# An attention and FFN block on one core: its first five chunks reordered, with two banks for the keys

## The chip, the cores and the metric

The kernel runs on one core of one Trainium2 chip. Its time is device microseconds of that core for one execution, and the median of three runs of the kernel before is 1037.33 us.

## The reference

For a batch of 4, with 2048 tokens of 512 channels each (float32):

```python
mod = (silu(c) @ wmod).reshape(4, 6, 1, 512)            # sa, ca, ga, sb, cb, gb
ga, gb = (away from zero: magnitude at least 0.25)
h = layernorm(x) * (1 + ca) + sa
Q = elu(h @ Wq + bq) + 1;  K = elu(h @ Wk + bk) + 1;  v = h @ Wv + bv
KV = sum over tokens of K * v;  Ksum = sum over tokens of K
V = Q * KV / (Q * Ksum + 1e-6)
x = x + ga * gelu(V @ Wo + bo)
h = layernorm(x) * (1 + cb) + sb
x = x + gb * (mx_fp6(h) @ mx_fp6(weight).T + bias)      # blocks of 32, one scale each
```

The queries of a batch need the sums over all its keys, so a chunk's queries and its output come after the last key of its batch.

## The kernel before, in words

The tokens are cut into 16 chunks of 512 (`CT`), four of them to a batch (`CB`). Every product is made of three float32r matmuls, high × high, low × high and high × low, over four blocks of 128 channels: 12 matmuls of 128x512 for one block of 128 output columns. `kk(j, fb)` is such a product for the keys of chunk j and block fb, `vv(j, fb)` for the values, `qq(q, fb)` for the queries of chunk q. Keys, values and queries each have a PSUM bank (`kvq_ps[K_]`, `kvq_ps[V_]`, `kvq_ps[Q_]`; in the unshortened listings `kvq_ps0`, `kvq_ps1`, `kvq_ps2`). Two banks `ta_ps` take the transposes of the normalised x (`ta(j, kb)`), `tx_ps` other transposes, `o_ps` two banks of output products.

There is no scheduler: each engine has a list of steps written out by hand, which it works through in order, and each step waits on semaphores. Queries run four chunks behind the keys (`QLAG`), and the output and FFN of a chunk five behind (`BLAG`). Chunks 0 to 4 stand in the lists step by step, and from chunk 5 on a loop repeats one order; the last chunks are written out again. The steps around a key product:

- PE: `ta(j, 0..3)`, then `kk` and `vv` in turn. `kk(j, fb)` waits until `k_ok` says that the bank is read (`k_or_v`, L390), `vv` for `v_ok`.
- ACT: `h_high` (L717) writes the high part of h from `ta_ps`. `exp_k` (L726, 729, 731) makes Exp, Relu and Identity into `ek`, the one tile for it, once `v_of` of the block before is done. `exp_q` (L742, 745, 747) does this for the queries in `xr`, `delta_high` (L760, 762) and `newton_a`, `newton_b` (DVE L1418, L1426) the reciprocal. `wd_high` (L823) makes the high part of the FFN weight.
- DVE: `h_low` (L1359); `k_of` (L1368) adds the bias to the key in PSUM, takes the maximum with `ek` and sums; `v_of` (L1378) multiplies with the value's bank and sums. `stats_a(j + 1)` (L1339, L1343) and `norm_a(j + 1)` (L1351) normalise the next chunk of x; between them stands `rstd_a` on POOL (L1115, L1117). `q_of` (L1401), `minus_x` (L1411), `wd_low` (L1563), `weight_low` (L1432), `batch_sums` (L1385 to L1393), `x2_add` (L1453).
- POOL: `wd_scale(m, kb)` (L1158) multiplies the FFN weight of batch m by its gate row, into one of two halves of `wdt`, so each waits for the `wd_low` two before. `wd_high` and `wd_low` split it, and SP stores it (`store_wd`) for batches 3, 2 and 1; batch 0 stays.
- SP issues all loads and stores in one queue, in order, and waits there for each one's tile: `load_xa`, `spill` (h of a chunk to DRAM), `load_hq` (back for the queries), `load_xb` (x again for the residual).

At the start stand small pieces: `mod_row` and `late_row` (L486, four matmuls in full float32) make the modulation rows, `shift_rows` and `shift_columns` (L501 to L511) the biases that the shift `sa` adds to keys, values and queries: 8 matmuls into an `o_ps` bank, `shift_copy` on the DVE (L1525) to SBUF, four transposes into `tx_ps`, `shift_bias` on the DVE (L1533 to L1540). `ffn_weight(t)` (L1547 to L1558) quantises the FFN weight on the DVE, and `ffn_weight_columns` (L527) transposes it on the PE into `WD_BANKS`, from where ACT copies it (`wd_copy`, L816).

```python
return kvq_ps[Q_ if (j, fb) == (0, 1) else K_]          # k_bank(j, fb)
when(pe, (k_ok, v_ok)[which], KB * j + fb - (which == K_ and j == 0 and 0 < fb < 3))
when(pe, q_ok, KB * q + (fb if is_chunk(q + QLAG) else max(fb - 2, 0)))
```

## Time and profile before

| | |
|---|---|
| median of 3 runs | 1037.33 us (1036.98 to 1039.61) |
| the profiled execution | 1038.02 us, its span 1036.2 us |
| PE busy | 998.4 us, 96% |
| PEld (weight loads) | 799.5 us, 77% |
| DVE busy | 785.5 us, 76% |
| ACT busy | 591.4 us, 57% |
| POOL busy | 465.2 us, 45% |
| chain that ended last | PE 76%, DVE 10%, ACT 4%, issue 4%, DMA 3%, POOL 2% |

PE is the matmul part of TensorE, DVE is VectorE, ACT ScalarE, POOL GpSimd; SP issues the DMAs. Busy time is the time that instructions of an engine were in work; a matmul's end is modelled, so neighbouring ones overlap (0.39 us long, 0.23 us from start to start). The span is the stretch from the first to the last instruction. In a view of instructions in order of time, the bracket behind an instruction is its engine's idle time before it, with what ended that.

### The profile page before, as it was taken

The numbers are of one execution on the slowest core, as the hardware profiler recorded it, in microseconds if no ns is written. First come the engines' busy times: TensorE is split into PE (matmuls) and PEld (weight loads), VectorE is DVE, ScalarE is ACT, GpSimd is POOL, SyncE is SP. The second block draws the span as 40 slices with busy tenths as digits, with TensorE's granted clock in tenths as the row PEclk, the third lists the DMA queues.
The fourth block names the chain that finished last, engine by engine and source line by source line (L and its number), as shares of the span: only waits on it lengthen the run. The fifth ranks groups of instructions, "written<-read, shape, count | busy, mean of one in ns | idle before, by whom it ended". The sixth has DMA issues, their size and how long they took to land.

```text
span 1036.2 us, 13515 instructions
## 1 busy us (share of the span) xinstructions
PE 998.4 (96%) x4556; PEld 799.5 (77%) x4556; DVE 785.5 (76%) x1531; ACT 591.4 (57%) x972; POOL 465.2 (45%) x439
## 2 busy tenths in 40 slices
...
PEclk9999999999999999999999999999999999999999
...
GB/s 300 278 122 272 177 162 221 228 38 162 114 112 163 112 183 51 206 150 122 153 122 163 46 218 64 152 212 123 163 76 158 57 86 133 131 174 122 62 51 71
DMA packets 47348, 147.99 MB, mean 143 GB/s; under 512 B 4632, under 2 KB 4632, under 8 KB 37552
## 3 DMA queue, kind: packets, MB, share of 16 engines
...
## 4 chain that ended last, share of the span: by engine, by line
PE 76%; DVE 10%; ACT 4%; issue 4%; DMA 3%; POOL 2%; SPq 0%; ACTq 0%; DVEq 0%; POOLq 0%
PE kvq_ps L374 40%; PE o_ps L374 24%; PE ta_ps L374 3%; PE ta_ps L387 3%; DMA xa<-x 2%; PE o_ps L486 2%; PE tx_ps L465 2%; DVE h L1468 1%; DVE st6a L1339 1%; DVE hu_lo L1426 1%; DVE y L1495 1%; PE o_ps L455 1%; DVE amax L1475 1%; ACT xr L745 1%; ACT xr L742 1%
## 5 line engine op out<-in xcount | busy, mean ns | idle before, releaser
L374 PE MATMUL kvq_ps<-hu_hi,w_hi 128*128 128x512 f32 x512 | 203.8, 398 | 6.3 <-DVE ek L1378 4.1
L374 PE MATMUL kvq_ps<-hu_lo,w_hi 128*128 128x512 f32 x512 | 199.8, 390 | 0.0
L374 PE MATMUL kvq_ps<-hu_hi,w_lo 128*128 128x512 f32 x512 | 199.6, 390 | 0.0
L1123 POOL TENSOR_TENSOR g<-g,rows 128x512 f32<-128x512 f32 x52 | 72.8, 1408 | 262.6 <-ACT g L782 262.6
L374 PEld LDWEIGHTS kvq_ps<-hu_hi,w_hi 128*128 128x128 f32 x512 | 96.2, 188 | 30.3 <-DVE ek L1378 5.8
L374 PEld LDWEIGHTS kvq_ps<-hu_lo,w_hi 128*128 128x128 f32 x512 | 96.1, 188 | 20.6
L374 PEld LDWEIGHTS kvq_ps<-hu_hi,w_lo 128*128 128x128 f32 x512 | 96.3, 188 | 18.8
L1141 POOL TENSOR_TENSOR h<-y,s 128x512 f32<-128x512 fp8e4 x64 | 82.7, 1293 | 62.3 <-DVE y L1495 62.3
L1137 POOL TENSOR_TENSOR h<-h,rows 128x512 f32<-128x512 f32 x64 | 92.6, 1450 | 39.7 <-ACT h L791 39.7
L1468 DVE SCALAR_TENSOR_TENSOR h<-h,rsb,rows 128x512 f32<-128x512 f32 x64 | 86.3, 1349 | 25.8 <-POOL rsb L1131 25.0
L374 PE MATMUL o_ps<-wd_hi,xd_hi 128*128 128x512 f32 x256 | 103.2, 403 | 1.3 <-DVE xd_lo L1503 1.1
L374 PE MATMUL kvq_ps<-hq_hi,w_hi 128*128 128x512 f32 x256 | 101.6, 397 | 1.9 <-DVE xr L1401 1.9
L1401 DVE SCALAR_TENSOR_TENSOR xr<-kvq_ps,b_all,xr 128x512 f32<-128x512 f32 x64 | 48.0, 750 | 69.4 <-ACT xr L747 69.4
L374 PE MATMUL o_ps<-wd_lo,xd_hi 128*128 128x512 f32 x256 | 100.5, 393 | 0.0
L374 PE MATMUL o_ps<-wd_hi,xd_lo 128*128 128x512 f32 x256 | 100.3, 392 | 0.0
L374 PE MATMUL kvq_ps<-hq_lo,w_hi 128*128 128x512 f32 x256 | 100.0, 391 | 0.0
L374 PE MATMUL kvq_ps<-hq_hi,w_lo 128*128 128x512 f32 x256 | 99.8, 390 | 0.0
L742 ACT ACTIVATE xr<-kvq_ps,b_all 128x512 f32<-128x512 f32 x64 | 43.9, 686 | 85.3 <-PE kvq_ps L374 85.2
L726 ACT ACTIVATE ek<-kvq_ps,b_all 128x512 f32<-128x512 f32 x64 | 43.7, 683 | 64.3 <-PE kvq_ps L374 34.0
L1453 DVE SCALAR_TENSOR_TENSOR g<-g,misc 128x512 f32<-128x512 f32 x52 | 46.9, 902 | 37.1 <-POOL g L1123 36.9
L1150 POOL TENSOR_TENSOR g<-g,rows 128x512 f32<-128x512 f32 x52 | 73.2, 1408 | 0.0
L1368 DVE SCALAR_TENSOR_TENSOR ek<-kvq_ps,b_all,ek 128x512 f32<-128x512 f32 x64 | 47.9, 748 | 33.1 <-ACT ek L731 32.0
...
## 6 DMA issues: line engine op xcount, KB each, us to landing
xa<-x SPq DMA_DIRECT2D x16, 1024.0 KB, 6.6
h_spill<-hu_hi SPq DMA_DIRECT2D x16, 1024.0 KB, 7.5
h_spill<-hu_lo SPq DMA_DIRECT2D x16, 1024.0 KB, 9.7
hq_hi<-h_spill SPq DMA_DIRECT2D x16, 1024.0 KB, 5.3
hq_lo<-h_spill SPq DMA_DIRECT2D x16, 1024.0 KB, 7.6
...
```

What stands on the lines that cost most here:

```text
L374: last = pe.matmul(psum, a, b, start=start and m == 0, stop=stop and m == len(parts) - 1)
L387: last = pe.transpose(ta_ps[kb % 2][:, t * P:(t + 1) * P], xa[:, t, kb * P:(kb + 1) * P], ident[:, :])
L726: nc.scalar.activation(ek[:, :], k_bank(j, fb)[:, :], ACT.Exp, bias=b_all[:, j // CB, BK, fb:fb + 1]).then_inc(ke_ok, 1)
L742: nc.scalar.activation(xr[:, fb, :], q_bank(q, fb)[:, :], ACT.Exp, bias=b_all[:, q // CB, BQ, fb:fb + 1]).then_inc(qe_ok, 1)
L1123: nc.gpsimd.tensor_tensor(gt(b)[:, t, :], gt(b)[:, t, :], rows[:, GA, :], ALU.mult).then_inc(gg_ok, 1)
L1137: nc.gpsimd.tensor_tensor(h2[:, t, :], h2[:, t, :], rows[:, CB1, :], ALU.mult).then_inc(cb_ok, 1)
L1141: nc.gpsimd.tensor_tensor(h2[:, t, :].rearrange("p (b e) -> p b e", e=BLK), y8[:, t % 2, :].rearrange("p (b e) -> p b e", e=BLK), s64[:, t ...
L1150: nc.gpsimd.tensor_tensor(gt(b)[:, t, :], gt(b)[:, t, :], rows[:, GBB, :], ALU.add).then_inc(x2b_ok, 1)
L1368: nc.vector.scalar_tensor_tensor(out=ek[:, :], in0=k_bank(j, fb)[:, :], scalar=b_all[:, j // CB, BK1, fb:fb + 1], in1=ek[:, :], op0=ALU.ad ...
L1401: nc.vector.scalar_tensor_tensor(out=xr[:, fb, :], in0=q_bank(q, fb)[:, :], scalar=b_all[:, q // CB, BQ1, fb:fb + 1], in1=xr[:, fb, :], op ...
L1453: nc.vector.scalar_tensor_tensor(out=gt(b)[:, t, :], in0=gt(b)[:, t, :], scalar=1.0, in1=xb[:, t % 2, :], op0=ALU.mult, op1=ALU.add, accum ...
L1468: nc.vector.scalar_tensor_tensor(out=h2[:, t, :], in0=h2[:, t, :], scalar=rsb[:, t:t + 1], in1=rows[:, SB, :], op0=ALU.mult, op1=ALU.add). ...
```

## The change

Six things are changed, all but one of them within chunks 0 to 4:

1. In chunks 0 to 3 the keys use the key bank and the query bank in turn (even blocks, odd blocks), and `kk` waits for the key two before. `qq(0, 0)` waits for the last key of chunk 3, whose bank it takes. The fourth transpose of the FFN weight moves from the query bank to `ta_ps[1]`, and `ta(3, 1)` waits for its copy.
2. The transposed shift of the keys gets a bank of its own, `ta_ps[1]`; `shift_bias(K_)` no longer waits for the value's columns, and `exp_k(0, 0)` only for the key's bias. The value's `shift_copy` goes to `h2[:, 3]` instead of `ek`. `late_row(0)` comes ahead of `kk(0, 1)` and writes to `ta_ps[0]`, for which `ta(1, 0)` waits.
3. On the DVE `v_of(j, 3)` comes ahead of `stats_a(j + 2)`, and `k_of(j + 1, 0)` ahead of `norm_a`; `stats_a(5)` and `norm_a(5)` move back to behind `q_of(0, 2)` and `q_of(0, 3)`.
4. In chunk 4 `qq(0, 0)` is ahead of `kk(4, 0)`, and so on: each query group one place earlier.
5. The parts of the FFN weight (`wd_high`, `wd_low`) and of the output weight (`weight_high`, `weight_low`) are spread otherwise over chunks 3 and 4, and the gate row of batch 2 sits in `lt`, that of batch 1 in `misc[:, 1]`.
6. SP: `spill(4)` comes ahead of `store_wd(1)`, and in the loop `load_xb(b, 3)` ahead of `load_xa(j + 1)` and `spill(j)`.

```diff
-        WD_BANKS = [tx_ps, o_ps[0], o_ps[1], kvq_ps[Q_]]
+        WD_BANKS = [tx_ps, o_ps[0], o_ps[1], ta_ps[1]]
-        SAW_ROOM = (h2[:, 2], ek, h2[:, 3])
+        SAW_ROOM = (h2[:, 2], h2[:, 3], h2[:, 2])
+        SAWT_BANKS = [ta_ps[1], tx_ps, tx_ps]
+        SAW_COLS = [0, 2 * KB * NB, 4 * KB * NB]
+        ROW_BANKS = [ta_ps[0], o_ps[1], o_ps[0], o_ps[1]]
-        GB_ROOM = (h2[:, 3, :], lt[:, :], misc[:, 1, :], misc[:, 0, :])
+        GB_ROOM = (h2[:, 3, :], misc[:, 1, :], lt[:, :], misc[:, 0, :])
...
-            return kvq_ps[Q_ if (j, fb) == (0, 1) else K_]
+            return kvq_ps[Q_ if j < QLAG and fb % 2 else K_]
...
+            spill(4)
             store_wd(1)
...
-            spill(4)
             load_hq(1)
...
                 load_xb(b, 2)
+                load_xb(b, 3)
                 if j + 1 < NCH:
                     load_xa(j + 1)
                 spill(j)
-                load_xb(b, 3)
...
+                    if j == 1:
+                        pe.wait_ge(row_cp, 1)
+                        pe.wait_ge(bias_cp, 3)
                 when(pe, hlo_ok, KB * j + kb - 1)
+                if (j, kb) == (3, 1):
+                    pe.wait_ge(wd_cp, KB)
...
-                when(pe, (k_ok, v_ok)[which], KB * j + fb - (which == K_ and j == 0 and 0 < fb < 3))
+                when(pe, (k_ok, v_ok)[which], KB * j + fb - (which == K_ and j < QLAG))
...
+                if q == 0 and fb == 0:
+                    pe.wait_ge(k_ok, KB * QLAG)
...
-                pe.wait_ge(*((saw_cp, 1), (saw_cp, 2), (saw_cp, 3), (row_cp, 2))[m])
-                mod_row(o_ps[m % 2], room).then_inc(row_ok, 1)
+                pe.wait_ge(*((hlo_ok, 3), (saw_cp, 2), (saw_cp, 3), (row_cp, 2))[m])
+                mod_row(ROW_BANKS[m], room).then_inc(row_ok, 1)
...
             vv(0, 0)
+            shift_columns(K_)
             shift_rows(V_)
-            shift_columns(K_)
+            late_row(0)
             shift_columns(V_)
             kk(0, 1)
-            late_row(0)
...
-            act.wait_ge(bias_cp, 5)
+            act.wait_ge(bias_cp, 3)
             exp_k(0, 0)
...
-                dve.wait_ge(bias_ok, max(which, V_) + 1)
+                dve.wait_ge(bias_ok, which + 1)
...
+            exp_k(4, 3)
+            const_high(0)
             nc.scalar.preload_act_table_set(GELU_SET)
-            const_high(0)
```

What the written-out lists become is shown at three places. First the PE, where chunk 3 ends and chunk 4 begins; of each product the first of its 12 matmuls is shown (`kvq_ps0` the key bank, 1 the value bank, 2 the query bank, `hq_hi` a query). Before, from kk(3, 3) to qq(0, 0):

```order
L374 MATMUL kvq_ps0<-hu_hi,w_hi 128x512
...
L374 MATMUL kvq_ps1<-hu_hi,w_hi 128x512
...
L374 MATMUL kvq_ps0<-hu_hi,w_hi 128x512
...
L374 MATMUL kvq_ps1<-hu_hi,w_hi 128x512
...
L374 MATMUL kvq_ps2<-hq_hi,w_hi 128x512
```

And in the change:

```order
L377 MATMUL kvq_ps2<-hu_hi,w_hi 128x512
...
L377 MATMUL kvq_ps1<-hu_hi,w_hi 128x512
...
L377 MATMUL kvq_ps2<-hq_hi,w_hi 128x512
...
L377 MATMUL kvq_ps0<-hu_hi,w_hi 128x512
...
L377 MATMUL kvq_ps1<-hu_hi,w_hi 128x512
...
L377 MATMUL kvq_ps2<-hq_hi,w_hi 128x512
```

The last key of chunk 3 is in the query bank, the first query group follows it after one value product, and the second one comes two products after that.

Second the DVE, where chunk 2 ends and chunk 3 begins: k_of(2, 3), then v_of(2, 3) (`kv_acc`), stats_a(4) and norm_a(4). Before:

```order
L1368 SCALAR_TENSOR_TENSOR ek,k_acc<-kvq_ps,b_all,ek 128x512
L1339 BN_STATS st6a<-xa 128x6 x4
L1343 BN_AGGR mva<-st6a 128x2 x4
L1378 SCALAR_TENSOR_TENSOR ek,kv_acc<-kvq_ps,b_all,ek 128x512
L1351 TENSOR_SCALAR xa<-xa,mva,rsa 128x512 x4
L1368 SCALAR_TENSOR_TENSOR ek,k_acc<-kvq_ps,b_all,ek 128x512
```

And in the change:

```order
L1378 SCALAR_TENSOR_TENSOR ek,k_acc<-kvq_ps,b_all,ek 128x512
L1388 SCALAR_TENSOR_TENSOR ek,kv_acc<-kvq_ps,b_all,ek 128x512
L1349 BN_STATS st6a<-xa 128x6 x4
L1353 BN_AGGR mva<-st6a 128x2 x4
L1378 SCALAR_TENSOR_TENSOR ek,k_acc<-kvq_ps,b_all,ek 128x512
L1361 TENSOR_SCALAR xa<-xa,mva,rsa 128x512 x4
L1388 SCALAR_TENSOR_TENSOR ek,kv_acc<-kvq_ps,b_all,ek 128x512
```

v_of(2, 3) moves ahead of the statistics, and k_of(3, 0) ahead of the normalisation, which now stands in front of v_of(3, 0).

Third the DVE in the second half of chunk 4, from q_of(0, 2) to norm_a(5), which exists only in the change in this form:

```order
L1411 SCALAR_TENSOR_TENSOR xr<-kvq_ps,b_all,xr 128x512
L1421 TENSOR_SCALAR xr<-xr,nkse 128x512
L1349 BN_STATS st6a<-xa 128x6 x4
L1353 BN_AGGR mva<-st6a 128x2 x4
L1573 TENSOR_TENSOR wd_lo<-misc,wd_hi 128x512
L1378 SCALAR_TENSOR_TENSOR ek,k_acc<-kvq_ps,b_all,ek 128x512
L1428 SCALAR_TENSOR_TENSOR xr<-xr,hu_hi 128x512
L1436 SCALAR_TENSOR_TENSOR hu_lo<-xr,hu_hi 128x512
L1573 TENSOR_TENSOR wd_lo<-misc,wd_hi 128x512
L1388 SCALAR_TENSOR_TENSOR ek,kv_acc<-kvq_ps,b_all,ek 128x512
L1411 SCALAR_TENSOR_TENSOR xr<-kvq_ps,b_all,xr 128x512
L1421 TENSOR_SCALAR xr<-xr,nkse 128x512
```

Directly behind these rows comes norm_a(5) (L1361, four instructions). Before, the statistics stood ahead of v_of(3, 3), and norm_a(5) ahead of k_of(4, 0).

## Rows read from the trace of the kernel before

**Rows 1.** Windows, one loop: length, busy (count) of PE, PEld, DVE, ACT, POOL; clock, DMA share, GB/s.
```profile
246.00:305.00 59.00, 59.00 (x278) 48.95 (x277) 44.48 (x88) 35.08 (x59) 27.69 (x26) 1.00 0.35 125
```

**Rows 2.** Waits of the PE, 0 to 190 us: total, times, longest.
```profile
PE kvq_ps L374 <- DVE ek L1378: 4.1, 4, 1.3
PE kvq_ps L374 <- DVE ek L1368: 1.1, 5, 0.4
PE kvq_ps L374 <- DVE xr L1401: 1.1, 3, 0.6
```

**Rows 3.** PE in order of time, chunk 0: start, us, instruction [idle before <- releaser].
```profile
22.27 0.50 PE L374 MATMUL kvq_ps<-hu_hi,w_hi 128*128 128x512 f32 x1
...
32.57 0.41 PE L511 MATMUL tx_ps<-ident,h 8*128 8x8 f32 x4 [0.85 <-DVE h L1525]
33.17 0.41 PE L511 MATMUL tx_ps<-ident,ek 8*128 8x8 f32 x4 [0.19 <-DVE ek L1525]
33.51 0.50 PE L374 MATMUL kvq_ps<-hu_hi,w_hi 128*128 128x512 f32 x1
...
36.45 3.60 PE L486 MATMUL o_ps<-wof,st 128*4 128x512 f32 x8
...
42.88 1.03 PE L387 MATMUL ta_ps<-ident,xa 128*128 128x128 f32 x8
```

**Rows 4.** PE in order of time, chunk 3: kk(2,3), kk(3,0), vv(3,0), kk(3,1), ta(4,0).
```profile
116.31 0.48 PE L374 MATMUL kvq_ps<-hu_hi,w_hi 128*128 128x512 f32 x1
...
122.19 0.50 PE L374 MATMUL kvq_ps<-hu_hi,w_hi 128*128 128x512 f32 x1 [0.18 <-DVE ek L1368]
...
126.58 0.50 PE L374 MATMUL kvq_ps<-hu_hi,w_hi 128*128 128x512 f32 x1 [1.34 <-DVE ek L1378]
...
130.01 0.50 PE L374 MATMUL kvq_ps<-hu_hi,w_hi 128*128 128x512 f32 x1 [0.40 <-DVE ek L1368]
...
135.58 1.04 PE L387 MATMUL ta_ps<-ident,xa 128*128 128x128 f32 x8
```

**Rows 5.** The chain in order of time, attn(0, 0): start, length, what.
```profile
187.01 2.72 PE o_ps L374 x12
```

**Rows 6.** DVE in order of time, end of chunk 2: stats_a(4), v_of(2, 3), norm_a(4).
```profile
123.00 2.47 DVE L1339 BATCH_NORM_STATS2 st6a<-xa 128x6 f32<-128x512 f32 x4 [0.87 <-DMA xa<-x]
...
125.80 0.72 DVE L1378 SCALAR_TENSOR_TENSOR ek<-kvq_ps,b_all,ek 128x512 f32<-128x512 f32 x1
...
127.36 1.92 DVE L1351 TENSOR_SCALAR xa<-xa,mva,rsa 128x512 f32<-128x512 f32 x4 [0.83 <-POOL rsa L1117]
```

**Rows 7.** ACT and DVE in order of time: exp_k(3, 2) and its k_of.
```profile
139.42 0.69 ACT L726 ACTIVATE ek<-kvq_ps,b_all 128x512 f32<-128x512 f32 x1 [1.93 <-PE kvq_ps L374]
...
141.48 0.75 DVE L1368 SCALAR_TENSOR_TENSOR ek<-kvq_ps,b_all,ek 128x512 f32<-128x512 f32 x1 [3.01 <-ACT ek L731]
```

**Rows 8.** DVE groups, 142.9 to 187 us: busy us, mean ns, idle before.
```profile
L1418 DVE SCALAR_TENSOR_TENSOR xr<-xr,hu_hi 128x512 f32<-128x512 f32 x4 | 3.9, 977 | 2.4 <-ACT hu_hi L762 2.4
```

**Rows 9.** DVE and POOL in order of time: a newton_a and a wd_scale together.
```profile
169.00 1.83 DVE L1418 SCALAR_TENSOR_TENSOR xr<-xr,hu_hi 128x512 f32<-128x512 f32 x1 [0.18 <-ACT hu_hi L762]
...
168.99 1.29 POOL L1158 TENSOR_TENSOR misc<-g,h 128x512 f32<-128x512 f32 x1 [7.49 <-DVE wd_lo L1563]
```

**Rows 10.** DMA issues up to 250 us: KB each, median us to landing.
```profile
ffn_columns<-wd_lo SPq DMA_DIRECT2D x3, 1024.0 KB, 7.0
```

**Rows 11.** SP in order of time, one loop: load_xa.
```profile
252.87 0.38 SPq L211 DMA_DIRECT2D xa<-x  x1
```

**Rows 12.** DVE in order of time, the same loop: x2_add(b, 1) and stats_a.
```profile
254.54 0.68 DVE L1453 SCALAR_TENSOR_TENSOR g<-g,misc 128x512 f32<-128x512 f32 x1
...
282.13 2.46 DVE L1339 BATCH_NORM_STATS2 st6a<-xa 128x6 f32<-128x512 f32 x4
```

**Rows 13.** The page, granted TensorE clock in 40 slices of the span, in tenths.
```profile
PEclk9999999999999999999999999999999999999999
```

**Rows 14.** PE in order of time: the first mod_row.
```profile
9.60 6.48 PE L486 MATMUL o_ps<-wof,st 128*4 128x512 f32 x8 [9.60 <-DMA wof<-wmod]
```

More of the change, by code:

```diff
@@ L509, in shift_columns @@
                 for ob in range(KB):
-                    col = 2 * KB * NB + (which * KB + ob) * 2 * NB
-                    last = pe.transpose(tx_ps[:, col:col + 2 * NB], SAW_ROOM[which][0:2 * NB, ob * P:(ob + 1) * P],
+                    col = SAW_COLS[which] + ob * 2 * NB
+                    last = pe.transpose(SAWT_BANKS[which][:, col:col + 2 * NB], SAW_ROOM[which][0:2 * NB, ob * P:(ob + 1) * P],
                                         ident[0:2 * NB, 0:2 * NB])
@@ L604, in _ @@
             vv(3, 3)
+            qq(0, 0)
             kk(4, 0)
             vv(4, 0)
-            qq(0, 0)
+            qq(0, 1)
             kk(4, 1)
-            qq(0, 1)
             vv(4, 1)
@@ L871, in _ @@
             wd_high(2, 1)
+            exp_k(3, 1)
             wd_high(2, 2)
-            exp_k(3, 1)
             wd_high(2, 3)
@@ L1618, in _ @@
             w_low(V_)
+            shift_copy(K_)
+            shift_bias(K_, BK, BK1, 0)
             stats_a(1)
-            shift_copy(K_)
             shift_copy(V_)
-            shift_bias(K_, BK, BK1, 0)
             shift_bias(V_, BV, None, 3)
+            k_of(0, 0)
+            row_in(0)
+            v_of(0, 0)
             norm_a(1)
-            k_of(0, 0)
-            v_of(0, 0)
             k_of(0, 1)
@@ L1631, in _ @@
             h_low(1, 1)
-            row_in(0)
             k_of(0, 2)
@@ L1638, in _ @@
             k_of(0, 3)
+            v_of(0, 3)
             stats_a(2)
-            v_of(0, 3)
+            k_of(1, 0)
             norm_a(2)
-            k_of(1, 0)
-            ffn_weight(0)
             shift_copy(Q_)
             v_of(1, 0)
+            ffn_weight(0)
+            k_of(1, 1)
+            v_of(1, 1)
             away_from_zero(GA, 0)
@@ L1648, in _ @@
             ffn_weight(1)
-            k_of(1, 1)
             away_from_zero(GB, 1)
-            v_of(1, 1)
+            h_low(2, 0)
             row_in(2)
-            h_low(2, 0)
             ffn_weight(2)
@@ L1658, in _ @@
             ffn_weight(3)
-            row_in(3)
-            bias_row()
             h_low(2, 2)
@@ L1663, in _ @@
             k_of(1, 3)
+            v_of(1, 3)
+            row_in(3)
+            bias_row()
             stats_a(3)
-            v_of(1, 3)
+            k_of(2, 0)
             norm_a(3)
-            k_of(2, 0)
             v_of(2, 0)
@@ L1681, in _ @@
             k_of(2, 3)
+            v_of(2, 3)
             stats_a(4)
-            v_of(2, 3)
+            k_of(3, 0)
             norm_a(4)
-            k_of(3, 0)
+            v_of(3, 0)
             wd_low(2, 0)
-            v_of(3, 0)
             wd_low(2, 1)
+            k_of(3, 1)
+            v_of(3, 1)
             wd_low(2, 2)
-            k_of(3, 1)
-            wd_low(2, 3)
-            v_of(3, 1)
             h_low(4, 0)
             h_low(4, 1)
+            wd_low(2, 3)
             k_of(3, 2)
```

78 lines of the change are left out of this document (39 added, 39 removed).

## The prediction

> **What bounds the kernel now.** I read four views in this order. First the windows view: in a whole loop of the steady part the PE is busy for 59.00 of 59.00 us while the DVE works 44.48 [rows 1]. There the PE alone sets the pace, and no chunk can start earlier than the PE reaches it. Second, the PE's waits up to 190 us, the part that the change rewrites [rows 2]. Beside the first load, which stays, they are 4.1 us in four waits for L1378 (v_of, which empties the value bank), 1.1 in five for L1368 (k_of, which empties the key bank), 1.1 in three for L1401 (q_of, the query bank); to these come 0.85 us at the key shift's columns and 0.19 at the value's [rows 3]. Third, the starts of the PE's products in chunk 3 [rows 4]. A product of 12 matmuls takes 2.72 us when nothing holds it [rows 5], but vv(3,0) starts 4.39 us after kk(3,0), and kk(3,1) 3.43 us after that. Fourth, the DVE beside it, for what stands in front of the late instruction [rows 6, 7].
>
> Because the PE is full from 187 us on, a microsecond taken from its waits ahead of that arrives undiminished at the end. The whole question is how many of them go, and what comes in their place. The later waits, past 780 us, belong to the last chunks and are not touched.
>
> **What a wait costs.** A wait costs more than the idle time that the view names, since the pipeline drains and fills again: from kk(3,0) to vv(3,0) 4.39 − 2.72 = 1.67 us for an idle of 1.34, and the product that ends at 135.58 took 0.13 more than two times 2.72 with its partner [rows 4, 5]. I take 0.3 us beyond the idle for each. The twelve waits on k_of, v_of and q_of cost 4.1 + 1.1 + 1.1 + 12 × 0.3 = **9.9 us**.
>
> **Part 1, keys on two banks.** In chunks 0 to 3 a key product now waits for the key two before it. Exp, Relu and Identity need 2.06 us from the first's start to k_of's (139.42 to 141.48) and k_of 0.75 [rows 7], together 2.8 against the 2.72 of the value product that stands between two keys: hence idles of 0.18 at each kk(j,0) and 0.40 at kk(3,1) [rows 4]. With a second bank there are 5.4 us more. These waits go, with one exception: qq(0,0) now follows vv(3,3) on the very bank that kk(3,3) left, and waits for its k_of as kk(4,0) did before: 0.2 + 0.3 = 0.5 us stay. The fourth FFN transpose must leave that bank; it takes the second transpose bank, which is free by then, as kk(2,0) has already waited for its last reader: nothing.
>
> **Part 2, v_of ahead of stats_a.** The long waits have one cause: stats_a(j+1) stands on the DVE between k_of and v_of, itself waits 0.87 us for xa, and works 2.47 + 0.3; only then comes v_of at 125.80 [rows 6]. The diff puts v_of first. stats_a loses nothing, since its transposes come 8 us later. That removes the v_of waits in chunks 1 to 4. But k_of(j,0) and norm_a now stand in front of v_of(j,0). For chunk 3 (times of the changed kernel, here and below, are replayed: the new order on each engine, each instruction as soon as its engine and its releaser are done, by durations of before; the PE is 5 us ahead by then): xa(4) lands about 118 instead of 123.0, v_of(2,3) ends then, stats_a to 120.9, k_of(3,0) to 122.9, norm_a (1.92 [rows 6]) to 124.8, v_of to 125.5, and vv(3,1) could start at 125.4. I charge 0.5 us there. In chunk 2 the FFN transposes (1.75 us) stand in between, and in chunk 1 the mod_row and shift_rows(Q): nothing.
>
> **Part 3, the front of chunk 0.** From kk(0,0) at 22.27 to the end of vv(0,1) at 42.88 it is 20.61 us [rows 3]. The work in it is 4 products at 2.72, two shift_rows of 8 matmuls (8 × 0.23 = 1.8 each), two columns (0.34, from 33.17 to 33.51) and a mod_row (3.6): 18.8, and 0.5 for refills behind the transposes (kk(0,1), from 33.51 to 36.45, takes 2.94). The key's columns now have a bank that nothing else uses and stand behind vv(0,0), and the mod_row covers the value's shift_copy, behind stats_a. That leaves 19.3: **1.3 us** gained. v_of(0,0) ends at 38.8 by the replay, behind shift_bias(V), k_of and row_in, just when vv(0,1) wants its bank: no slack.
>
> **Part 4, queries one group ahead.** qq(0,1) to qq(0,3) each have two products more ahead of them, 5.4 us, where exp_q and q_of need 2.06 + 0.75 behind the group. The three waits (and their refills, in the 9.9) go.
>
> **Part 5, what is late next.** The DVE must now finish in chunk 4 what the PE does in less time, and stats_a(5) and norm_a(5), which stood around v_of(3,3) and were in good time, are moved behind q_of(0,2) and q_of(0,3). From the end of qq(0,2) the DVE queue reads: q_of, minus_x, stats_a(5), wd_low, k_of, newton_a, newton_b, wd_low, v_of, q_of, minus_x, norm_a(5). Ten of these are single instructions of at most 0.75 us [rows 7], taken at 0.64 on average: 6.4. With 2.8 for stats_a and 1.9 for norm_a that is 11.1, behind 2.2 for exp_q: 13.3. The PE has four products and const_row (8 × 0.23) in that time: 12.7. So ta(5,0) waits 0.6 us for xn, and 0.3 of refill.
> On top, wd_scale(0,2) on POOL falls on newton_a(0,2). The trace shows that pair once: newton_a took 1.83 us, where the other three of its group took 0.69 ((3.9 − 1.83) / 3), as wd_scale began 0.01 before it [rows 8, 9]. I take that 1.15 once on this path. The Trainium skill (SBUF — State Buffer, Who interferes with whom) says that a DVE instruction with two SBUF inputs fully blocks behind a GpSimd instruction that reads SBUF; this row agrees (1.14 lost of 1.29). Were all six wd_scale of this stretch to land so on the path, that rule would take 6 × 1.29 = 7.7 us, nearly the gain.
> ta(5,0) in sum: 0.6 + 0.3 + 1.1 = **2.0 us**.
>
> **Part 6, queues.** SP: store_wd(1) is issued when wd_low(1,3) is done, about 155, lands a median 7.0 us later [rows 10] and is wanted by wd_high(0,0) on ACT at 163: 0.8 of slack, with exp_k(4,2) behind it. spill(4) goes ahead of it and of the x loads: h_high(5,0) no longer depends on it. In the loop, load_xb(b,3) passes load_xa and spill; it waits for x2_add(b,1), which ends at 255.2, so load_xa goes out 2.7 us after its 252.87 and is wanted by stats_a at 282.1 [rows 11, 12]: nothing. The GELU table load moves behind const_high, where ACT waits for products anyway. const_low ends about 179.2, attn(0,0) wants it at 180.8.
>
> **Sum.** 9.9 + 1.3 = 11.2 us of waits in the front; 0.5 + 0.5 + 2.0 stay or come; and for four places with under 1 us of slack (vv(0,1), ta(2,3), vv(2,1), kk(4,3)) I charge 0.1 each. 11.2 − 3.4 = **7.8 us** gained. The profiled execution took 1038.02 (span 1036.2), so 1030.2; the median of the three runs is 0.69 lower, 1037.33, and on it the forecast is **1029.5 us**. Its bounds: with only the 0.5 of qq(0,0) left, 10.7 gained, 1026.6; with chunk 4 two microseconds worse than replayed, 5.5 gained, 1031.8.
>
> **Rival A: DVE and ACT bound chunk 4** (0.14). Each step there waits for the other engine, in fixed orders, and my slacks (0.6 at kk(4,3), 0.8 at the store) are sums of a dozen durations. If the store lands 4 us behind its median, exp_k(4,2) slips 3.2 us and k_of and kk(4,3) with it. Then 3 to 5.5 are gained: 1032 to 1034.3. For it: the DVE queue of part 5 is already longer than the PE's work beside it. Against: what is late there delays the PE once, since each bank has products of slack elsewhere.
>
> **Rival B: two banks don't help** (0.05). There is one ek tile, so exp_k must wait for the v_of before it; if that chain, not the bank, sets the pace, the PE stalls one product later. The chain is 2.06 + 0.75 + 0.75 = 3.6 us a pair [rows 7] against 5.44 of PE, so it bites only where the DVE puts 1.8 us more between (chunk 1, with the FFN weight and the gates). If it did in all four chunks, k_of waits and their refills stay (1.1 + 5 × 0.3) and half of the v_of ones (2.7): some 2.5 gained, 1034.8, within what counts as no change.
>
> **Rival C: slower through the loop's load queue** (0.02). In every loop load_xa(j+1) and spill(j) now stand behind a wait on x2_add(b,1). Once that passes 275 us in the loop shown, xa, a megabyte as the store is [rows 10], is late for stats_a at 282.1, and lateness comes back each loop: 1 us in each of ten loops gives −7.8 + 10, 1039.5. Against it: it ends about 255.2, twenty microseconds early [rows 12].
>
> **Rival D: the TensorE clock** (0.02). The granted clock was full in all the front, through idles of 1.34 us between products, that is the 2.4 GHz level [rows 4, 13]. Only the first mod_row, after 9.6 us of idleness, took 6.48 us where the later took 3.60 [rows 3, 14]. One chunk of eight products (21.8 us) at that ratio of 1.8 would add 17: 1047. The change makes idles shorter and fewer, which speaks against it. The Trainium skill (TensorE: Matmul & The Clock Gate, A second HAM failure mode: psum-queue depth-cycling) tells of a kernel that cycled through PSUM banks, idled briefly between groups and lost its full clock by it; by that rule two key banks would be a risk, and no row here shows such a fall.
>
> **How the numbers follow.** A change of under 0.3%, 3.1 us, is about what this measurement can't tell from none. The forecast case (5.5 to 10.7 gained) has 0.77, A 0.14, B 0.05, C and D 0.04. Faster: 0.77 and most of A, 0.89. Same: B and the rest of A, 0.07. Slower: 0.04. The range takes the forecast's upper gain, 1026.5, and reaches over A to 1034.0.
>
> **What would show it.** Right: no wait on L1378's or L1368's successor longer than 0.5 us before chunk 4, attn(0,0) starting near 179 instead of 187.0 [rows 5], a wait of ta(5,0) for xa's norm of 0.5 to 2 us as the longest new one, loops of 59.0 us as before. Wrong: waits in chunk 4 of over 3 us in sum (A), in the first chunks of kk or vv for more than 2 us (B), any PE idle between 190 and 770 us (C), a granted clock below 1.0 in the front (D).

## The result, and the profile after

The changed kernel takes 1027.99 us (median of 4, 1027.66 to 1028.78), beside 1038.47 for the kernel before (median of 4, measured together with it): a ratio of 0.990 with a 95% interval of 0.989 to 0.991, 10.5 us faster. The forecast was 1029.5 within 1026.5 to 1034.0. The profiled execution took 1027.66 us, span 1025.9; before, 1038.02 and 1036.2.

The PE's waits from 20 to 185 us (total, times, longest); before they were [rows 2]:

```profile
PE ta_ps L395 <- DVE xa L1361: 1.5, 1, 1.5
PE kvq_ps L377 <- DVE ek L1388: 0.4, 1, 0.4
PE kvq_ps L377 <- DVE ek L1378: 0.3, 1, 0.3
```

Of 7.3 us of idleness (6.3 in twelve waits and 1.04 at the columns), 2.2 is left, in three waits. The lines of the new kernel are k_of L1378, v_of L1388, norm_a L1361. In order of time, the PE of the changed kernel at the places of [rows 3 to 5]: kk(0,0), the columns of K and V, kk(0,1), ta(1,0), then vv(3,1), qq(0,0), ta(5,0) and last the matmul that adds the row `crow` to attn(0,0):

```profile
22.18 0.50 PE L377 MATMUL kvq_ps<-hu_hi,w_hi 128*128 128x512 f32 x1
...
29.70 0.41 PE L521 MATMUL ta_ps<-ident,h 8*128 8x8 f32 x4
...
35.51 0.41 PE L521 MATMUL tx_ps<-ident,h 8*128 8x8 f32 x4
35.85 0.50 PE L377 MATMUL kvq_ps<-hu_hi,w_hi 128*128 128x512 f32 x1
...
41.45 1.03 PE L395 MATMUL ta_ps<-ident,xa 128*128 128x128 f32 x8
...
125.23 0.50 PE L377 MATMUL kvq_ps<-hu_hi,w_hi 128*128 128x512 f32 x1 [0.39 <-DVE ek L1388]
...
141.23 0.47 PE L377 MATMUL kvq_ps<-hq_hi,w_hi 128*128 128x512 f32 x1 [0.28 <-DVE ek L1378]
...
174.69 1.09 PE L395 MATMUL ta_ps<-ident,xa 128*128 128x128 f32 x8 [1.48 <-DVE xa L1361]
...
181.10 0.39 PE L465 MATMUL o_ps<-crow,sel 128*128 128x512 f32 x1
```

That matmul comes behind the twelve of attn(0,0); it lies at 181.10, before at 189.56. I use it as the end of the front. The lead grows where the forecast put it: 1.43 us at ta(1,0), 3.22 at ta(2,0), 5.32 at ta(3,0), 7.48 at ta(4,0), 8.51 at ta(5,0), 8.46 here. Then it stays at 8.4 to 8.6 up to 836 us, and at 873 it is 10.15. From 190 to 780 us the PE is full in both. So the front gave 8.5 us, and 1.7 came from somewhere else. The windows view shows where. Its columns are the window, the busy time of PE, PEld, DVE, ACT and POOL, the granted clock, the DMA share and GB/s. Before:

```profile
860.00:880.00 20.00, 18.11 (x73) 14.46 (x73) 16.77 (x29) 10.07 (x18) 12.86 (x11) 0.91 0.51 170
```

After:

```profile
860.00:880.00 20.00, 19.92 (x89) 16.46 (x90) 12.78 (x24) 8.97 (x16) 15.15 (x14) 1.00 0.60 198
```

In the profile of before the granted clock fell in this stretch, in that of after it did not, though both PEs idle 1.89 us for the same instruction ahead of it. 20 × 0.09 = 1.8 us is the missing piece. Whether it belongs to the change was the first question for the runs.

### The profile page after: what moved, and what is told of

It reads as the page before. It is cut to its first block, busy times and chain, and to the rows that moved or that the text cites. A ratio compares the mean times of both kernels' runs of the same rounds, so it can differ in the third digit from the quotient of the medians.

```text
span 1025.9 us, 13520 instructions
## 1 busy us (share of the span) xinstructions
PE 993.4 (97%) x4556; PEld 798.8 (78%) x4556; DVE 784.4 (76%) x1531; ACT 590.7 (58%) x972; POOL 465.0 (45%) x439
## 4 chain that ended last, share of the span: by engine, by line
PE 79%; DVE 9%; issue 4%; ACT 4%; POOL 2%; DMA 2%; SPq 0%; ACTq 0%; DVEq 0%; POOLq 0%
PE kvq_ps L377 42%; PE o_ps L377 24%; PE ta_ps L395 3%; PE ta_ps L377 3%; PE tx_ps L475 2%; PE o_ps L496 2%; DVE h L1478 1%; DVE hu_lo L1436 1%; DVE y L1505 1%; PE o_ps L465 1%; DVE amax L1485 1%; DMA wof<-wmod 1%; ACT xr L755 1%; ACT xr L752 1%; DMA xa<-x 1%
## 5 line engine op out<-in xcount | busy, mean ns | idle before, releaser
L1478 DVE SCALAR_TENSOR_TENSOR h<-h,rsb,rows 128x512 f32<-128x512 f32 x64 | 81.9, 1281 | 23.9 <-POOL rsb L1141 21.6
L1463 DVE SCALAR_TENSOR_TENSOR g<-g,misc 128x512 f32<-128x512 f32 x52 | 49.8, 959 | 34.9 <-POOL g L1133 34.9
L1378 DVE SCALAR_TENSOR_TENSOR ek<-kvq_ps,b_all,ek 128x512 f32<-128x512 f32 x64 | 47.8, 747 | 31.5 <-ACT ek L741 30.4
```

Source lines behind the costliest of these rows:

```text
L1378: nc.vector.scalar_tensor_tensor(out=ek[:, :], in0=k_bank(j, fb)[:, :], scalar=b_all[:, j // CB, BK1, fb:fb + 1], in1=ek[:, :], op0=ALU.ad ...
L1463: nc.vector.scalar_tensor_tensor(out=gt(b)[:, t, :], in0=gt(b)[:, t, :], scalar=1.0, in1=xb[:, t % 2, :], op0=ALU.mult, op1=ALU.add, accum ...
L1478: nc.vector.scalar_tensor_tensor(out=h2[:, t, :], in0=h2[:, t, :], scalar=rsb[:, t:t + 1], in1=rows[:, SB, :], op0=ALU.mult, op1=ALU.add). ...
```

## The experiments

Each kernel is given by its difference from the changed kernel or from the one before. The kernel before, measured beside the runs, has medians of 1037.77 us (beside e1_vof, e2_banks, e12_both and e9_tail), 1039.23 (beside c0_after, e3_onebank, e4_queue and e5_stats) and 1038.58 (beside the rest). Three numbers of each profile carry the argument: the **stretch** from kk(0,0) to the row matmul of attn(0,0), how often the granted clock fell in it (a short stretch at a lower clock, counted once each), and the **rest** from there to the end of the span. One table for all:

| kernel | kk(0,0) at | row of attn(0,0) at | stretch | clock falls in it, near | rest | falls in 855 to 875 | median of all runs |
|---|---|---|---|---|---|---|---|
| before | 22.27 | 189.56 | 167.29 | none | 846.6 | yes | 1038.47 |
| before, again (b0_before) | 21.47 | 189.89 | 168.42 | 33 | 845.0 | no | 1038.61 |
| before, v_of early (e1_vof) | 21.44 | 191.22 | 169.78 | 33, 130 | 846.4 | yes | 1038.04 |
| before, two banks (e2_banks) | 21.38 | 192.19 | 170.81 | 33, 130 | 844.7 | no | 1038.32 |
| before, both (e12_both) | 21.22 | 186.87 | 165.65 | 33 | 846.7 | yes | 1035.29 |
| changed | 22.18 | 181.10 | 158.92 | none | 844.8 | no | 1027.99 |
| changed, again (c0_after) | 22.23 | 181.15 | 158.92 | none | 845.0 | no | 1027.92 |
| one key bank (e3_onebank) | 22.02 | 182.25 | 160.23 | none | 846.5 | yes | 1028.32 |
| old load order (e4_queue) | 22.10 | 180.94 | 158.84 | none | 844.3 | no | 1028.31 |
| old chunk 4 (e9_tail) | 20.72 | 182.80 | 162.08 | 142 | 846.6 | yes | 1031.61 |
| stats_a(3) early (e14_chunk2) | 20.64 | 182.10 | 161.46 | none | 846.5 | yes | 1031.76 |
| stats_a(5) moved (e5_stats) | 21.33 | 179.56 | 158.23 | none | 846.5 | yes | 1027.08 |
| and norm_a(5) (e6_norm5) | 21.87 | 178.78 | 156.91 | none | 845.1 | no | 1025.06 |
| and norm_a(4) (e8_both) | 21.02 | 177.63 | 156.61 | none | 845.0 | no | 1024.84 |

The profiles part cleanly by the fall near 865 us: the rest is 846.4 to 846.7 with it, 844.3 to 845.1 without. All of these profiles have another fall between 1005 and 1025 us.

### Is the gain the front's, and does part 1 hold?

**c0_after**, the changed kernel once more:

> The changed kernel once more, as the yardstick for the three runs beside it. In the first pair of profiles the start of attn(0,0) lies 8.46 us ahead and the end 10.36 us; the other 1.7 us come between 836 and 873 us, where the kernel before ran at a granted clock of 0.94 and 0.89. Theory 'front': only the 8.5 us belong to the change, the rest is how the clock happened to fall, so over five rounds the gain is 8 to 9.5 us (ratio 0.991 to 0.992) and attn(0,0) again starts near 181.1. Rival 'all of it': the loop's load order or the earlier start gives the other 1.7 us in every run: 10 to 10.5 us, ratio 0.990.

1027.92 (1027.83 to 1028.91), ratio 0.989 with 0.988 to 0.991: the gain is again over 10 us, while the stretch is shorter by 8.4 and no more. Neither theory as written: the front is worth 8.4, and yet the medians differ by more, each time.

The granted clock is on record for every execution, not only for the profiled ones, as a mean over the span. One fall takes 0.0016 to 0.0017 of it (the profiled changed kernel has one in its span, and 0.998). Of 61 executions of the kernel before, beside the runs and in b0_before, and of the changed kernel's eight (its own four and c0_after):

| mean granted clock | before: executions, median | changed: executions, median |
|---|---|---|
| 1.000 | 3, 1036.12 us | none |
| 0.998 | 17, 1036.83 us | 4, 1027.87 us |
| 0.997 | 6, 1037.70 us | 4, 1028.47 us |
| 0.995 or 0.996 | 35, 1039.11 us | none |

At equal clock the changed kernel is 9.0 us (0.998) and 9.2 us (0.997) faster. More than half of the executions of before ran at 0.995 and none of the changed kernel's did, which accounts for the other 1.5 us between the medians.

**e4_queue**:

```diff
-                load_xb(b, 3)
                 if j + 1 < NCH:
                     load_xa(j + 1)
                 spill(j)
+                load_xb(b, 3)
```

> The changed kernel with the loop's load queue in the order of before: load_xb(b,3) behind load_xa and spill. Theory 'front' (part 6, the reorder costs and brings nothing): within 0.5 us of the changed kernel. Rival 'all of it': the earlier xb tile is what brings the 1.7 us beyond the front, so this is 1.5 to 2 us slower than the changed kernel, with the lead over before back at 8.5 us at the end.

1028.31 against 1027.92 beside it, and the rest is 844.3, the shortest of all. The load order brings nothing and costs nothing. That leaves the clock for the 1.7 us, as the table above has it.

**e3_onebank**:

```diff
-            return kvq_ps[Q_ if j < QLAG and fb % 2 else K_]
+            return kvq_ps[Q_ if (j, fb) == (0, 1) else K_]
...
-                when(pe, (k_ok, v_ok)[which], KB * j + fb - (which == K_ and j < QLAG))
+                when(pe, (k_ok, v_ok)[which], KB * j + fb - (which == K_ and j == 0 and 0 < fb < 3))
```

> The changed kernel with the keys of chunks 1 to 3 back on one bank (chunk 0 keeps its second bank for kk(0,1) as before). Theory 'waits add up' (my part 1): a key product waits for exp and k_of of the key before it, 2.8 us against the 2.72 of the value product between them, at kk(1,0), kk(2,0), kk(3,0) some 0.18, at kk(3,1) 0.4 and more where norm_a now stands ahead of v_of, and 0.3 of refill each: 2 to 3 us slower than the changed kernel, waits of keys for k_of of 1 to 1.5 us in the profile. Rival B (the one ek tile sets the pace, not the bank): no more than 0.5 us slower, the waits only change their name.

Between the two theories: the stretch is 1.3 us longer. Keys wait 0.18 to 0.19 at four places (kk(1,0), kk(2,0), kk(3,0), kk(3,1)), 0.74 where the kernel before had 0.95: kk(3,1) waits 0.18 instead of 0.40, because k_of(3,0) now stands ahead of norm_a(4). vv(3,1)'s wait goes in exchange. DVE (k_of(3,0), norm_a(4)), then kk(3,1) on the PE of e3_onebank:

```profile
122.82 0.75 DVE L1378 SCALAR_TENSOR_TENSOR ek<-kvq_ps,b_all,ek 128x512 f32<-128x512 f32 x1 [0.94 <-ACT ek L741]
...
123.50 1.91 DVE L1361 TENSOR_SCALAR xa<-xa,mva,rsa 128x512 f32<-128x512 f32 x4
...
123.63 0.50 PE L377 MATMUL kvq_ps<-hu_hi,w_hi 128*128 128x512 f32 x1 [0.18 <-DVE ek L1378]
```

By the stretch part 1 is worth 1.3 us here, not 2.1. By the times it is worth less: the median is 0.4 us above that of c0_after, inside the range that the forecast gave to rival B, and the median of four executions each can't decide between the two.

**e5_stats** is told below, with the better version.

### Parts 1 and 2 each alone, and chunk 4

**e1_vof**, from the kernel before, the same move for each j = 0 to 3, written once:

```diff
-            stats_a(j + 2)
             v_of(j, 3)
+            stats_a(j + 2)
```

> The kernel before with one part of the change alone: v_of(0..3, 3) ahead of stats_a(2..5) on the DVE (part 2). Judged by the start of attn(0,0), 189.56 in before, since the end also carries a clock dip of some 1.7 us near 860 us that comes in some executions. Theory 'waits add up': the four waits of vv(j,0) for v_of go, 4.05 us of idleness and 4 times 0.3, 5.2 us in all: attn(0,0) near 184.3. Rival 'the parts need each other': stats_a and norm_a now both stand ahead of k_of(j+1,0), which on one key bank holds kk(j+1,1); 1 to 1.4 us come back as key waits in chunks 3 and 4, whose xa lands late, and only 2.5 to 4 us are gained: attn(0,0) at 185.5 to 187.

**e2_banks**, from the kernel before: the edits of k_bank, WD_BANKS, of the key's wait and of the waits at ta(3,1) and qq(0,0) alone.

> The kernel before with the two key banks alone (part 1). Theory 'waits add up': the waits of keys for k_of in chunks 1 to 3 go, 0.95 us of idleness and 4 times 0.3, 2.1 us: attn(0,0) near 187.4 instead of 189.56. Rival 'they hide behind the value's wait': kk(j,0) starts earlier, but vv(j,0) waits for v_of behind stats_a, whose time the DVE and the DMA set, so its wait grows by what kk(j,0)'s lost; only kk(3,1)'s 0.4 + 0.3 is gained, attn(0,0) near 188.9, and the v_of waits grow from 4.1 to 4.6 us or more.

**e12_both**, from the kernel before, the edits of both:

> The kernel before with both: v_of ahead of stats_a, and two key banks. Theory 'waits add up': 5.2 + 2.1 = 7.3 us, attn(0,0) near 182.3. Rival 'the parts need each other': each alone gives less than its waits, together more than their sum, since the second key bank takes what stats_a and norm_a put ahead of k_of: 6.5 to 7.3 together against 2.5 to 4 and 0.7 alone. A third outcome, 'one ek tile' (rival B of the prediction): both together bring no more than v_of's part alone.

Alone, neither part makes the kernel faster: ratios of 1.0006 (0.9994 to 1.0018) and 1.0007 (0.9998 to 1.0016). Both together give 0.997 (0.996 to 0.998). The waits say why. e2_banks, the PE's waits up to 192 us (v_of is its L1382):

```profile
PE kvq_ps L374 <- DVE ek L1382: 6.3, 4, 2.3
```

The key waits are gone but one, and the value's grew from 4.1 to 6.3: each key starts earlier, and the value behind it waits for the same v_of at the same time. In e1_vof it is the reverse: one wait of 0.3 for v_of is left, and those for k_of (L1368) grew from 1.1 to 3.6, the longest 2.00 at kk(3,1), where there was 0.40 [rows 4]. The DVE of e1_vof ahead of it, and then the PE's line:

```profile
122.57 2.47 DVE L1339 BATCH_NORM_STATS2 st6a<-xa 128x6 f32<-128x512 f32 x4
125.08 0.38 DVE L1343 BATCH_NORM_AGGREGATE mva<-st6a 128x2 f32<-128x6 f32 x4
126.93 1.92 DVE L1351 TENSOR_SCALAR xa<-xa,mva,rsa 128x512 f32<-128x512 f32 x4 [1.47 <-POOL rsa L1117]
128.76 0.75 DVE L1368 SCALAR_TENSOR_TENSOR ek<-kvq_ps,b_all,ek 128x512 f32<-128x512 f32 x1
...
129.57 0.72 PE L374 MATMUL kvq_ps<-hu_hi,w_hi 128*128 128x512 f32 x1 [2.00 <-DVE ek L1368]
```

Between the statistics and norm_a the DVE stands idle for 1.47 us until POOL has the reciprocal root. With v_of moved away nothing fills that hole, and k_of(3,0) comes behind it and behind norm_a. The change puts k_of(j + 1, 0) exactly there. That this order, more than the second bank, is what takes the wait away shows in e3_onebank: one key bank, v_of early and k_of ahead of norm_a, and kk(3,1) waits 0.18 instead of the 2.00 of e1_vof (e3_onebank has parts 3 to 6 as well). With both parts but without that order, e12_both still waits 1.32 at vv(3,1), since norm_a stands ahead of k_of. It also waits 1.02 at the query shift's columns, for shift_copy(Q_) behind norm_a(2) and ffn_weight(0); the changed kernel has no wait there. The changed kernel's DVE list puts ffn_weight(0) behind shift_copy(Q_) and v_of(1, 0), and k_of(1, 1) and v_of(1, 1) ahead of ffn_weight(1), moves in chunk 1 that the list of changes does not name and no step of the prediction priced. Counting out 1.6 us for each fall of the clock (below), the stretch is 166.6 for v_of alone, 167.6 for the banks alone, 164.0 for both: gains of 0.7, −0.3 and 3.2. Against b0_before, which fell at 33 us like the three, the gains are 0.2, −0.8 and 2.8, nearer to the medians (e12_both is 2.5 us below the kernel before, e1_vof 0.3 and e2_banks 0.6 above it). The rival "the parts need each other" is right in kind, and even its numbers were too high: 2.5 to 4 for v_of alone and 6.5 to 7.3 for both are missed.

**e9_tail**, the lists of chunk 4 as before, from behind kk(3,3) and vv(3,3) on the PE, from behind h_high(4,3) and h_low(4,3) on ACT and DVE, and rstd_a(5) ahead of wd_scale(0,0) on POOL:

> The changed kernel with chunk 4 as before: queries one group later again, stats_a(5) and norm_a(5) around v_of(3,3), the FFN weight parts and rstd_a(5) at their old places (parts 4 and 5). From ta(4,2) to attn(0,0) before took 47.61 us, the changed kernel 46.63. Theory 'parts 4 and 5 are worth their waits': the stretch is back at 47.6, with three waits for q_of of 1.1 in sum, and the kernel is 1.0 us slower than the changed one, attn(0,0) near 182.1. Rival 'chunk 4's rewrite gives nothing by itself': with v_of(3,3) early and two key banks the old order has no longer a wait in it, and the stretch stays at 46.6 or under.

The three waits for q_of are back (0.26 each), but the stretch is 3.2 us longer, not 1.0, some 1.6 of it a fall of the clock, and the median is 3.7 above that of c0_after. The longest wait is a new one, 2.19 at kk(4,0) for k_of(3,3). ACT of e9_tail:

```profile
137.41 1.15 ACT L833 ACTIVATE wd_hi<-misc 128x512 fp32r<-128x512 f32 x2 [2.88 <-DMA ffn_columns<-wd_lo]
138.47 0.67 ACT L736 ACTIVATE ek<-kvq_ps,b_all 128x512 f32<-128x512 f32 x1
```

wd_high(1,0) waits for the store of the part before, issued at 130.59, and exp_k(3,3) is queued behind it. In the kernel before this store was issued 6.3 us later and the PE was 9.3 us later (ta(4,2) at 141.95 instead of 132.63), and ACT did not wait. So by the trace it is the move of wd_high(1, ·) to behind exp_k(3,3) and exp_q(0,0), which the prediction gave no price, that lets the lead through; e9_tail undoes all of parts 4 and 5, and no run undoes this move alone.

### The clock, and a better order

**b0_before**, the kernel before once more:

> The kernel before once more, for a second profile of it. Theory 'a wait is idleness and 0.3': attn(0,0) again starts 167.3 us behind kk(0,0), granted clock full up to 190 us. Rival 'a wait also lets the clock fall': the clock falls behind one or more of its waits (31 us, 99 us, 126 us), so the stretch takes 1.6 or 3.2 us more, and that is where a gain of 10 us instead of 8.5 comes from; 25 executions of it ranged from 1035.69 to 1039.63.

**e14_chunk2**:

```diff
+            stats_a(3)
             v_of(1, 3)
             row_in(3)
             bias_row()
-            stats_a(3)
```

> The changed kernel with part 2 undone in one chunk: stats_a(3) ahead of v_of(1,3) again. Theory 'a wait is idleness and 0.3': vv(2,0) waits 1.7 to 2.1 us for v_of, kk(0,0) to attn(0,0) takes 2.0 to 2.4 us more, and every execution is so much slower. Rival 'a wait also lets the clock fall': three of the four profiles of the last call (the kernel before with one or both parts) show a granted clock of 0.75 right behind the idle second at 31 us, and clocks of 0.66 to 0.70 behind idles of 2 us, each worth some 1.6 us, where the changed kernel has none before 190 us. Then some executions, or the profile's, are 3.5 to 4 us slower and the times scatter in two groups 1.6 us apart.

The second profile of the kernel before has a fall where the first had none. Windows of the first profile:

```profile
30.00:35.00 5.00, 3.96 (x22) 2.33 (x21) 4.29 (x15) 0.34 (x1) 1.28 (x2) 1.00 1.04 380
35.00:40.00 5.00, 5.00 (x16) 1.57 (x14) 3.09 (x8) 4.87 (x7) 0.00 (x0) 1.00 0.77 320
```

and of the second, b0_before:

```profile
30.00:35.00 5.00, 3.64 (x20) 2.40 (x18) 4.29 (x15) 0.77 (x2) 1.28 (x2) 0.92 1.06 406
35.00:40.00 5.00, 5.00 (x13) 2.00 (x12) 2.63 (x7) 4.88 (x6) 0.00 (x0) 0.74 0.58 239
```

The same fall in e1_vof, in the PE's order of time, kk(0,1) and the mod_row behind it:

```profile
32.05 0.41 PE L511 MATMUL tx_ps<-ident,h 8*128 8x8 f32 x4 [1.14 <-DVE h L1525]
...
32.99 0.50 PE L374 MATMUL kvq_ps<-hu_hi,w_hi 128*128 128x512 f32 x1
33.33 0.40 PE L374 MATMUL kvq_ps<-hu_hi,w_lo 128*128 128x512 f32 x1
...
34.82 0.63 PE L374 MATMUL kvq_ps<-hu_hi,w_hi 128*128 128x512 f32 x1
35.25 0.63 PE L374 MATMUL kvq_ps<-hu_hi,w_lo 128*128 128x512 f32 x1
...
37.52 3.60 PE L486 MATMUL o_ps<-wof,st 128*4 128x512 f32 x8
```

Behind an idle of 1.14 us the matmuls start 0.43 us apart instead of 0.23, that is at the lower of the two levels, 1.2 instead of 2.4 GHz, and kk(0,1) takes 4.53 us instead of 2.94 [rows 3]: 1.6 us for one fall. The Trainium skill (TensorE: Matmul & The Clock Gate, A second HAM failure mode: psum-queue depth-cycling) tells of a PE that lost its full clock by short idles between groups of matmuls; this case agrees as to the idles. The page's kernel cycled through PSUM banks as it idled; here the falls stand in kernels with one key bank (b0_before, e1_vof) as in kernels with two (e2_banks, e12_both), and the changed kernel with two has none up to 190 us. So two key banks without the idles brought no fall.

An idle does not always bring one. Of the five profiles that have the idle near 32 us (0.85 to 1.24: the kernel before twice, e1_vof, e2_banks, e12_both) four fell there and the first did not; behind 2.00 and 2.31 us near 130 us both e1_vof and e2_banks fell, but behind 2.03 us near 100 us e2_banks did not, nor did any profile behind the 1.3 to 1.5 us at vv(1,0), vv(2,0), vv(3,0), vv(3,1) or ta(5,0); behind 2.48 us in e14_chunk2 nothing fell in the profiled execution, but its six runs spread from 1026.88 to 1034.21, where c0_after's lie within 1.1 us, and their mean clocks from 1.000 down to 0.995. Its median is 3.8 us above that of c0_after, for a stretch 2.5 longer. The six show neither two groups 1.6 us apart nor one common delay. Of the five profiles with the idle near 32 us, the one where the clock stayed full starts kk(0,0) at 22.27, the four others between 21.2 and 21.5. What decides this I cannot say.

So the rival is borne out in kind: a wait costs its idleness, 0.3 us, and in some executions up to 1.6 us for the clock. The twelve runs of b0_before lie at 1036.68 to 1036.79 (three, at 0.996 to 0.998 of the clock) and at 1038.28 to 1039.28 (nine, all at 0.995). But the fall near 33 us does not by itself make the difference: the profiled execution has it and is the fastest of the twelve. Its stretch is 1.13 us longer than the first profile's, not 1.6, as the wait at vv(2,0) behind the fall is 0.65 instead of 1.32. Its kk(0,0) had started 0.80 earlier, so the row of attn(0,0) came only 0.33 later, and the whole execution is 1.3 us shorter, with no fall near 865 us.

**e5_stats**:

```diff
             batch_sums(0)
+            stats_a(5)
             q_of(0, 0)
...
-            stats_a(5)
```

> The changed kernel with stats_a(5) moved from behind minus_x(0,2) to behind batch_sums(0), where the DVE sits idle for 3.39 us until exp_q(0,0) is done; xa(5) is issued at 135.53 and lands 7.8 us later, about 143.3. Theory 'the DVE queue of chunk 4 holds ta(5,0)' (my part 5): the 2.85 us leave the queue in front of norm_a(5), the wait of 1.48 us at ta(5,0) goes with its refill, attn(0,0) starts 1.5 to 1.8 us earlier, and as much arrives at the end: 1.5 to 1.8 us faster than the changed kernel. Rival 'ACT and POOL hold the chain' (exp_q, delta_high and wd_scale set the pace of chunk 4, the DVE only follows): norm_a(5) starts hardly earlier or its place is taken by a wait at kk(4,3) or vv(4,3); under 0.5 us gained.

0.7 us, in the stretch (158.23) and at ta(5,0), whose wait is 0.80 instead of 1.48: nearer to the rival. norm_a(5) still stands behind q_of(0,3), and that waits for exp_q(0,3). DVE of e5_stats:

```profile
169.99 0.75 DVE L1411 SCALAR_TENSOR_TENSOR xr<-kvq_ps,b_all,xr 128x512 f32<-128x512 f32 x1 [0.79 <-ACT xr L757]
170.77 0.49 DVE L1421 TENSOR_SCALAR xr<-xr,nkse 128x512 f32<-128x512 f32 x1
171.17 1.91 DVE L1361 TENSOR_SCALAR xa<-xa,mva,rsa 128x512 f32<-128x512 f32 x4
```

**e6_norm5** and **e8_both**, on top of it:

```diff
             k_of(4, 2)
+            norm_a(5)
             newton_a(0, 2)
...
             minus_x(0, 3)
-            norm_a(5)
```

and in e8_both also `v_of(3, 0)` ahead of `norm_a(4)`.

> The same without the move of norm_a(4). Theory: the 0.36 at vv(3,1) stays with its refill, kk(0,0) to attn(0,0) takes 157.2 us, 1.7 faster than the changed kernel and 0.6 slower than with the third move. Rival: norm_a(4) moved or not makes no difference, since v_of(3,1) then waits for something else.

> The changed kernel with three moves on the DVE: stats_a(5) behind batch_sums(0), norm_a(5) behind k_of(4,2) instead of behind minus_x(0,3), and norm_a(4) behind v_of(3,0) instead of ahead of it. Theory 'the wait of ta(5,0) is a matter of the order alone': norm_a(5) no longer waits for q_of(0,3), the waits of 1.48 at ta(5,0) and 0.36 at vv(3,1) go with their refills (some 0.3 each), only the 0.28 at qq(0,0) stays, and kk(0,0) to attn(0,0) takes 156.6 us (158.92 in the changed kernel, 158.23 with stats_a(5) alone): 2.3 us faster than the changed kernel. Rival 'another instruction is as late': 1.9 us of norm_a in front of newton_a(0,2) or q_of(0,3) come back as a wait at kk(4,3) or vv(4,3), and the stretch stays above 157.5.

The stretches are 156.91 and 156.61, forecast 157.2 and 156.6. In e8_both one wait up to 186 us is left beside the first load:

```profile
PE kvq_ps L377 <- DVE ek L1378: 0.3, 1, 0.3
```

Its median is 1024.84 us (1024.43 to 1024.98), ratio to before 0.987 (0.986 to 0.989): 13.7 us faster than the kernel before, and 3.1 below the median of c0_after, of which 2.3 are the stretch. The third move gave 0.3 instead of 0.6: in e6_norm5's profile vv(3,1) shows no wait either, as xa(4) landed 6.5 us after its issue there and 7.0 in the changed kernel's.

## Why the prediction was right, point by point

**Waits ahead of 187 us arrive undiminished**: right. attn(0,0) starts at 178.38 us instead of 186.84, forecast near 179. The lead is 8.46 there and 8.4 to 8.6 through the full stretch from 190 to 780 us.

**A wait costs its idle time and 0.3 us**: right for a mean. Chunk by chunk the lead grows by 1.79, 2.10 and 2.16 (ta(1,0) to ta(4,0)) for idle time of 1.14, 1.51 and 1.53 less and two net waits fewer each: 0.3 per wait. But the step was incomplete. It left out the clock (by the times, 1.5 us of the gain of 10.5), because of one sentence of rival D, that the granted clock was full through idles of 1.34 us: true of one execution, and false of the next, b0_before.

**Part 1** (2.1 us by the sum) and **part 2** (5.3, four waits of 4.1 in sum and their refills): the total came out, the shares did not, and that the total did is in part luck. e2_banks shows that the banks alone give nothing and e3_onebank that they are worth at most 1.3 in the changed kernel; e1_vof shows that v_of ahead of stats_a alone gives under 1. The step "that removes the v_of waits in chunks 1 to 4" is true by name, as e1_vof has only 0.3 of them left, but the time came back as waits for k_of. It is gained only with k_of(j + 1, 0) in the hole of 1.47 us ahead of norm_a. I took that order as a cost of 0.5 us at vv(3,1) (measured 0.39 of idleness there) and did not see that it was what made the rest possible. No run makes that move of k_of alone. Rival B, that two banks don't help, holds for them alone and not in this change.

**Part 3**: kk(0,0) to ta(1,0) takes 19.27 us, forecast 19.3. vv(0,1) doesn't wait.

**Part 4**: the three waits for q_of are gone. e9_tail has them back at 0.26 each.

**Part 5**: ta(5,0) waits 1.48 us; forecast 0.6 + 1.1 of idleness. The neighbour on the DVE that wd_scale(0,2) held up was newton_b(0,2), not newton_a. POOL, then DVE of the changed kernel:

```profile
168.51 1.29 POOL L1168 TENSOR_TENSOR misc<-g,h 128x512 f32<-128x512 f32 x1
...
167.92 0.69 DVE L1428 SCALAR_TENSOR_TENSOR xr<-xr,hu_hi 128x512 f32<-128x512 f32 x1
168.64 1.71 DVE L1436 SCALAR_TENSOR_TENSOR hu_lo<-xr,hu_hi 128x512 fp32r<-128x512 f32 x1
```

Of its 1.71 us 1.0 was lost beside the POOL instruction, as newton_a had lost 1.14 in [rows 9]. The Trainium skill (SBUF — State Buffer, Who interferes with whom) has it that such a pair excludes each other for the whole instruction; the rows agree. But e5_stats tempers the step: with 2.85 us of DVE work and this loss taken out of the queue, norm_a(5) came only 0.7 earlier relative to the PE, as exp_q(0,3) held it too.

**Part 6**: the store of wd_lo(1) was issued at 156.00 and had landed at 163.0, 7.0 us, as forecast; wd_high(0,0) waited 0.41 for it and delayed nothing. The loop's order costs nothing (e4_queue). The moved wd_high(1, ·), which no step priced, is, by the trace of e9_tail, what keeps 2.19 us away.

**Four thin slacks** at 0.1 each: none showed a wait; 0.4 too much. ta(5,0) took 1.48 of idleness and 0.3 of refill, 1.8 instead of 2.0; vv(3,1) and qq(0,0) took 0.39 and 0.28 with 0.3 of refill each, 1.3 instead of 1.0. Put in, these turn the 7.8 into 8.1, and the front gave 8.4.

**The sum** on the median: 7.8 forecast, 10.5 measured. 8.4 is the front; at equal granted clock the executions differ by 9.0 to 9.2, so the clock makes some 1.5 of it, and 0.6 to 0.8 stays open. The sum had no term for the clock. In the profiles the clock's part is the fall near 865 us, 1.7 us between executions with it and without, far behind the change and behind the same idle of 1.89 us in both kernels. Three of the five profiles of the kernel before and of its variants (e1_vof, e2_banks, e12_both) show it, and four of the nine of the changed kernel and its variants; which falls the executions without a profile had, and why the kernel before had more of them, is not shown. The forecast time is nearer than the forecast gain, 1029.5 against 1027.99, because the median of three that it started from, 1037.33, lies 1.2 us below that of the 61 executions; that is luck.

**Rivals**: A did not come (waits of 1.8 in chunk 4 in all), though its mechanism, exp_k behind a store that has not landed, is what e9_tail ran into. C did not come. D as written, a clock below 1.0 in the front of the changed kernel, did not come; turned around, a fall near 33 us stands in one of the two profiles of the kernel before, and it moved the row of attn(0,0) by 0.33 us.
